# Feed-forward turns of a decoder layer: the next rows are scaled, rounded and transposed at the start of a turn

### What does this kernel compute?

```python
x = x + attn(layernorm(x)); x = x + xattn(ctx, ctx, layernorm(x), ssm_kernel, D, 8)
x = x + ffn(layernorm(x), w_gate, w_up, w_down, subln_weight)   # x: (8, 256, 512), inner width 2048

def activation_quant(x):
    scale = 127.0 / clip(max(abs(x), axis=-1), EPS, None)
    return clip(round(x * scale), -128, 127) / scale
def weight_quant(w):                       # to -1, 0, 1
    scale = 1.0 / clip(mean(abs(w)), EPS, None)
    return clip(round(w * scale), -1, 1) / scale
def bit_linear(x, w): return einsum('bsh,oh->bso', activation_quant(x), weight_quant(w))

gate, up = bit_linear(x, w_gate), bit_linear(x, w_up)
activated = up * square(relu(gate))
activated = activated * rsqrt(mean(square(activated)) + 1e-6) * subln_weight
return bit_linear(activated, w_down)
```

### What was edited?

In turns 2 to 14 (`last and more`) ScalarE runs rows_scaled(t + 1) as the first work of the turn, ahead of relu(t, 0), where it stood behind relu(t, 1). GpSimd runs rows_integers(t + 1) ahead of its first weighing, where it stood behind the second. SyncE issues turn_rows(t + 1) right behind turn_act(t - 2) and ahead of the store and of place_next; in turns 2 to 5, written out, it stands ahead of turn_act, and so in turn 5 ahead of the wait for the last convolution sum. That wait moves behind the store.

```diff
         place_next(4)
         turn_rows(2, 0)
         place_next(5)
+        turn_rows(3, 1)
         turn_act(0, 0)
-        turn_rows(3, 1)
         place_next(6)
+        turn_rows(4, 0)
         turn_act(1, 1)
-        turn_rows(4, 0)
         for t in (4, 5):
+            turn_rows(t + 1, (t + 1) % 2)
             turn_act(t - 2, t % 2)
+            store(t - 4, t % 2)
             if t == 5:
                 sp.wait_ge(m.s_red.sem, H2)
-            store(t - 4, t % 2)
             place_next(t + 3, t // 5)
-            turn_rows(t + 1, (t + 1) % 2)
         with sp.Fori(3, 6) as i:
             for r in range(2):
                 turn_act(2 * i + r - 2, r)
+                turn_rows(2 * i + r + 1, 1 - r)
                 store(2 * i + r - 4, r)
                 place_next(2 * i + r + 3, 1)
-                turn_rows(2 * i + r + 1, 1 - r)
         for t in range(12, NT):
             turn_act(t - 2, t % 2)
+            if t + 1 < NT:
+                turn_rows(t + 1, (t + 1) % 2)
             store(t - 4, t % 2, 1)
             if t + 3 < NT:
                 place_next(t + 3, 1)
-            if t + 1 < NT:
-                turn_rows(t + 1, (t + 1) % 2)
@@ scalar @@
         def turn(t, r, after=True, last=True, rows=True, more=True, pair=0, parts=2, finals=2):
+            if more and last:
+                rows_scaled(t + 1)
             relu(t, 0)
             if after and not last:
                 rows_scaled(t + 1)
             if after:
                 square(t - 1, 3, 1 - r)
             relu(t, 1)
-            if more and last:
-                rows_scaled(t + 1)
             square(t, 0, r, after)
@@ gpsimd @@
             if not last:
                 rows_integers(t + 1, 1 - r, pair + r)
+            if last and more:
+                rows_integers(t + 1, 1 - r, pair + r)
             if last:
                 wait(pool, s_a8, t - 2, 1)
             weigh(t, 0, r)
...
             weigh(t, 1, r)
             if not last:
                 sums_root(t - 1)
-            if more and last:
-                rows_integers(t + 1, 1 - r, pair + r)
             if rows:
                 rows_root(t + 2)
```

### What does the profiler show before the change?

The page is one execution under the profiler, slowest core; times in us unless marked ns, Lnnn a source line. Parts: engine busy times, 40 slices in busy tenths (PEclk is TensorE's granted clock), DMA queues, the critical chain, the costliest instruction groups (busy, mean ns, idle before and its releaser), DMA issues.

```text
span 629.7 us, 9920 instructions
## 1 busy us (share of the span) xinstructions
PE 585.1 (93%) x2618; PEld 326.6 (52%) x2618; DVE 485.5 (77%) x911; ACT 456.7 (73%) x788; POOL 364.4 (58%) x330
## 2 busy tenths in 40 slices
PE   6799999999999998978999999999879799999997
PEld 5444453535364542556777777775334344444443
DVE  3628778787787784656787789978999799999975
ACT  1273777767766676258889888898888588978893
POOL 1042626272544535556777777775777577777763
PEclk9989999999999997999999999999999899999999
DMA  8794245646464735036556555653243433443431
GB/s 282 245 264 95 77 106 196 133 167 133 167 159 162 190 106 143 26 113 172 171 165 188 175 185 169 174 157 102 64 80 89 112 93 83 95 122 83 95 74 68
DMA packets 84797, 86.23 MB, mean 137 GB/s; under 512 B 42720, under 2 KB 58592, under 8 KB 84768
## 3 DMA queue, kind: packets, MB, share of 16 engines
q1 hardware_dynamic: 84768, 85.89, 49.8%
HBM read 51.71 MB, written 4.28 MB: 89 GB/s over the span
## 4 chain that ended last, share of the span: by engine, by line
PE 26%; DVE 15%; issue 8%; ACT 3%; DMA 2%; POOL 1%; DVEq 1%; SPq 0%; POOLq 0%; ACTq 0%
PE ps L843 22%; DVE toep L1484 4%; PE ps L1264 2%; DVE mb L1488 2%; DVE st L1412 1%; DVE x_all L1407 1%; ACT kv L1329 1%; PE ps L1309 1%; ACT kv L1327 1%; PE ps L1250 1%; DVE qo L904 1%; DMA toep<-krows 1%; DMA conv_part<-qo 1%; DVE bm L1504 0%; DVE cf L1440 0%
## 5 line engine op out<-in xcount | busy, mean ns | idle before, releaser
L843 PE MATMUL ps<-kv,toep 128*128 128x288 f32 x640 | 157.6, 407 | 6.1 <-DVE big L888 2.6
L843 PEld LDWEIGHTS ps<-kv,toep 128*128 128x128 f32 x640 | 120.7, 190 | 42.2 <-issue 8.7
L1264 PE MATMUL ps<-wt,xqt 128*128 128x512 bf16 x512 | 119.8, 383 | 16.6 <-DMA xqt<-xq 10.7
L771 POOL TENSOR_TENSOR pts<-big 128x512 f32<-128x512 f32 x64 | 85.1, 1337 | 52.6 <-ACT big L484 52.4
L484 ACT ACTIVATE big<-ps,kscale 128x512 f32<-128x512 f32 x128 | 85.2, 687 | 37.5 <-PE ps L286 35.3
L1622 POOL TENSOR_TENSOR big<-toep,wst 128x512 f32<-128x512 f32 x64 | 83.3, 1302 | 46.1 <-DVE toep L1484 45.6
L1264 PEld LDWEIGHTS ps<-wt,xqt 128*128 128x128 bf16 x512 | 48.4, 98 | 80.1 <-DVE toep L1484 12.6
L286 PE MATMUL ps<-qx,kx 128*128 128x512 f32 x128 | 75.9, 619 | 6.5 <-DMA qx<-kv 4.8
L831 POOL TENSOR_TENSOR kv<-ctx 128x768 f32<-128x768 f32 (+1 forms) x32 | 52.7, 1646 | 29.5 <-PE ps L843 22.8
L647 DVE RECIPROCAL yt<-ps 128x256 f32<-128x256 f32 (+1 forms) x24 | 54.8, 2285 | 17.0 <-PE ps L308 17.0
L896 DVE TENSOR_REDUCE qo<-big 128x2048 f32 (+1 forms) x30 | 67.6, 2254 | 0.0
(11 more groups left out here) (137 smaller groups left out, 965.9 us busy)
## 6 DMA issues: line engine op xcount, KB each, us to landing
qx<-kv SPq DMA_DIRECT2D x128, 128.0 KB, 2.4
wst<-in_wall SPq DMA_DIRECT2D x12, 1024.0 KB, 6.8
wst<-in_wall SPq DMA_DIRECT2D x48, 256.0 KB, 3.6
toep<-krows SPq DMA_DIRECT2D x32, 256.0 KB, 3.7
ctx<-in_ctxt SPq DMA_DIRECT2D x32, 192.0 KB, 2.5
qo<-in_xt SPq DMA_DIRECT2D x8, 512.0 KB, 4.0
out_y<-ot SPq DMA_DIRECT2D x16, 256.0 KB, 2.8
conv_part<-qo SPq DMA_DIRECT2D x14, 256.0 KB, 2.7
```

The lines of the kernel that those rows point to most:

```text
L771: nc.gpsimd.tensor_tensor(pts[:, n % 6, :], pt[:, 0, kv, gp * C:(gp + 1) * C], pt[:, 1, kv, gp * C:(gp + 1) * C], ALU.add).then_inc(s_ps.s ...
L843: mm = pe.matmul(m.ps[:, LB * r + lb, :].rearrange("p (b s) -> p b s", s=WIDE)[:, :, 0:PAIRS], m.toep[r][:, d * P:(d + 1) * P], m.kv[r][:, ...
L1264: mm = pe.matmul(bank[:, n % 2, :], xqt[r][:, k, :], wt[:, k, n * C:(n + 1) * C], start=(k == 0), stop=(k == CK - 1))
```

### How fast was the old version?

| what | us |
|---|---|
| median of 3 runs | 632.71 (632.63 to 634.07) |
| the profiled execution's own time | 631.47 |
| span of its profile | 629.7 |
| ScalarE relu L1327, mean of one | 0.58 |
| ScalarE square L1329, mean of one | 0.63 |
| TensorE L1264 idle, ended by the DMA xqt<-xq, from 450 to 600 us | 10.7 (9 times, longest 4.53) |
| VectorE L1484 idle, ended by ScalarE L1329, from 450 to 600 us | 3.4 (3 times, longest 2.78) |

### Did it help?

Run time went up by 0.56%.

The changed kernel takes 636.53 us (median of 14 runs, 633.17 to 639.91) against 632.78 us for the kernel before in the same comparison (median of 14 runs too, 630.65 to 635.05 but for a single one of 879.72): a ratio of 1.0056, 95% interval 1.0037 to 1.0076, so 2.3 to 4.8 us slower. The profiled execution took 637.61 us, its span is 635.8 us.

A forecast was written before the change was run, and what follows sets the result against it. The prediction took VectorE, with ScalarE close behind, to bound the feed-forward turns. Stalls of 2.6 + 0.8 + 3.6 = 7.0 us less 3.0 us regained in turn 6 gave +4.0 us: 636.7 us, range 633.5 to 639.5.

The forecast's parts named there:

- the chain from the reciprocal to the product: Start of a feed-forward turn: ScalarE needs 1.97 us, some 2.1 with hand-offs, after the reciprocal before chunk(t, 0) may start.
- The terms of the loop: VectorE's stalls at the first product of loop turns: 0.65 us in four and 0.2 us in four, 2.6 + 0.8 us.
- The term that was mis-sized: VectorE's stalls in turns 2 to 5, all taken like turn 5 as an estimate: about 0.9 us each, 3.6 us.
- The gain of turn 6: Turn 6's row transfer leaves long before, ending VectorE's 2.78 us wait at its first product and 0.3 us more: 3.0 us back.
- What the forecast took as free: GpSimd's earlier rounding fits its waits; 0.76 us leaving mid-turn gives nothing back; rows arriving earlier elsewhere only removes TensorE idling.
- The other way out: ScalarE finds the scaling's input early, mostly hiding the delay; only turn 6's stall goes: 629.7 us; faster by over 0.3%: 0.08.

### Why the forecast of 4 us slower came true

- **The bottleneck.** The forecast took VectorE, closely followed by ScalarE, for what sets a feed-forward turn, and TensorE's waits for its transposed rows for slack. The profile after bears that out: the 10.7 us that TensorE had waited for the rows' transfer between 450 and 600 us went to nothing, and all turns from 2 to 14 but turn 6 became longer.
- **The main cause of the slower time** is the place of one ScalarE instruction. The scaling of the next rows needs the last thing that VectorE makes in a turn, the reciprocal s127. Put ahead of relu(t, 0), it holds back the relu and its square, and VectorE stands idle at the first product of the next turn. With ScalarE's order changed alone the kernel took 640.6 us against 632.12 us. With the whole change but relu(t, 0) ahead of the scaling it took 629.75 us. The forecast priced the chain from the reciprocal to the product (scaling, relu, square, each waiting for the one before) at 2.1 us; it measured 2.01 and 2.09 us.
- **The terms of the loop.** The forecast let each loop turn lose 0.65 us or 0.2 us in alternation, 3.4 us over turns 6 to 13. Measured by the length of the turns: 0.56 to 0.58 us in turns 7, 9, 11 and 13, and 0.17 to 0.19 us in turns 8, 10 and 12, where VectorE had started the product 1.91 us after the reciprocal already. In the first kind the forecast took the chain 0.1 us too long.
- **The term that was mis-sized.** The forecast took turns 2 to 5 all like turn 5, 0.9 us each and 3.6 us together. They cost 1.09, 1.50, 0.84 and 0.82 us, together 4.25 us. At the start of turns 2 and 3 VectorE has no finished result to scale (L1517, 0.75 us), so less stands between the reciprocal and the first product, and more of ScalarE's chain is laid bare: stalls of 1.41 us. Turn 2 had already stalled 0.32 us, which is why it lost less than turn 3.
- **Turn 14 was left out.** The forecast counted twelve turns, and the new order holds in turn 14 as well. That turn became 0.82 us longer, but 0.70 us came back in the next two stretches, where VectorE had already stood idle for ScalarE (1.83 and 0.45 us in the kernel before, 1.60 us and nothing in the changed one). That the omission cost the forecast so little was luck.
- **The gain of turn 6.** Forecast 3.0 us. With nothing but its rows' transfer moved ahead of the wait for the last convolution sum, turn 6 became 3.17 us shorter and the kernel took 629.03 us, 0.51% less than before. In the changed kernel turn 6 is 2.72 us shorter, so the scaling takes 0.45 us of it back: its first product still waits 0.35 us. The forecast had counted this as 0.2 us among the losses. The forecast did not see that TensorE would then wait 1.97 us for the convolution part, whose transfer stays behind that sum; with turn 6's transfer moved alone TensorE waited 1.77 us there, and VectorE's first product had no idle time, so such a wait stayed off VectorE's path.
- **What the forecast took as free.** Earlier rounding on GpSimd was said to fit where GpSimd waited, the 0.76 us that leave the middle of ScalarE's turn to give nothing back, and the new order of the transfers had no cost in the sum. In the changed kernel with relu(t, 0) first all three are in place, and turns 7 to 13 together are as long as those of the kernel before to 0.02 us. Turn 2 is 0.26 us longer, and turn 14 0.30 us, which comes back right behind it. The parts on GpSimd and SyncE are shown to be free together; SyncE's new order without the earlier rounding cost 1.97 us in turn 5 of its one trace.
- **The other way out**, that ScalarE would find its input early and hide the delay, did not come: ScalarE waited for s127 in 13 turns (2 to 14), 9.8 us in all, so the input came after ScalarE was ready for it every time.
- **The sum.** In the traces it is 4.25 - 2.72 + 2.85 + 0.12 = 4.5 us, in the medians 3.75 us (2.3 to 4.8), beside a forecast of 4.0 us. Against the traces, turns 2 to 5 were forecast 0.65 us too low, the loop 0.1 us too high (3.4 us against 2.85 + 0.45), the gain of turn 6 0.17 us too low, and what follows the loop 0.12 us too low. That the medians came within 0.25 us of the forecast is partly luck: the interval is 2.5 us wide, and the two profiled executions lie 1.3 us below and 1.1 us above their medians.
- The Trainium skill, page "VectorE: DVE Perf Modes", section on the TRN2 errata, gives ScalarE 172 + N cycles from PSUM and 224 + N from SBUF at 1.2 GHz, which for 512 elements makes an estimate of 0.57 and 0.61 us. The relu from PSUM took 0.58 us and the square from SBUF 0.63 us, so the trace agrees within 3%.

### What carries over to other kernels?

Before an instruction is moved to the head of an engine's turn, look up when its input is made: if it is the last product of the engine that sets the pace, everything queued behind the move inherits that lateness. Here the early transfer of the rows was to be had as well with the scaling behind relu(t, 0), the work that the bottleneck needs first. Waiting time of an engine with slack is no measure of what can be gained (10.7 us of waits for rows were worth the 3 us of the one wait that reached VectorE), and of a change with several parts each is worth running by itself: a single transfer held all the gain.

### What did the runs show of the hardware?

Behind some of TensorE's waits for data the granted clock was low, and the matmuls behind the wait took longer. Two answers on stretches of time, the first of the kernel before, the second of the changed one (length, busy us and count of PE, PEld, DVE, ACT and POOL, then the granted clock, the DMA share and GB/s), and between them three rows from the timeline of the kernel before:

```profile
499.50:503.00 3.50, 3.43 (x11) 1.50 (x12) 0.72 (x3) 1.47 (x3) 0.03 (x1) 0.59 1.00 225
```

```profile
499.57 3.27 PE L1264 MATMUL ps<-wt,xqt 128*128 128x512 bf16 x8 [4.53 <-DMA xqt<-xq]
499.97 0.15 PEld L1264 LDWEIGHTS ps<-wt,xqt 128*128 128x128 bf16 x1 [0.28 <-issue]
500.40 0.15 PEld L1264 LDWEIGHTS ps<-wt,xqt 128*128 128x128 bf16 x1 [0.28 <-issue]
```

```profile
502.20:504.20 2.00, 0.07 (x1) 0.00 (x0) 1.93 (x5) 0.69 (x3) 1.41 (x2) 1.00 0.44 131
504.20:508.00 3.80, 3.77 (x13) 1.75 (x14) 3.07 (x6) 3.49 (x7) 2.69 (x3) 0.62 0.89 168
```

After 4.5 us of idling the mean clock was 0.59 of 2.4 GHz, near its lower level of 1.2 GHz, and eight matmuls took 3.27 us where they took 1.90 us elsewhere. In the changed kernel it was 1.00 during a wait of 1.97 us and 0.62 behind it, and the eight matmuls there took 3.23 us. With SyncE's order alone it was 0.59 behind a wait of 2.72 us, and they took 3.42 us. Yet with only turn 6's transfer moved the eight matmuls behind a wait of 1.77 us took 1.89 us at a clock of 1.00. What decides between the two is not shown by these traces. The Trainium skill, page "TensorE: Matmul & The Clock Gate", section "Wait — 56ns, not 53.3ns?", puts cold matmuls of 512 columns 426.7 ns apart. In the kernel before, the weight loads between the slow matmuls started at 499.97, 500.40, 500.82 and 501.25 us, some 0.43 us apart, so the trace agrees.
